# Narrower score and gate matmuls on TensorE, and one wait less, in a fused MoE, recurrence and attention kernel

**Profiler page.** The page is one execution under the profiler, slowest core; times in us unless marked ns, Lnnn a source line. Parts: engine busy times, 40 slices in busy tenths (PEclk is TensorE's granted clock), DMA queues, the critical chain, the costliest instruction groups (busy, mean ns, idle before and its releaser), DMA issues.

```text
span 442.4 us, 13043 instructions
## 1 busy us (share of the span) xinstructions
PE 416.9 (94%) x4550; PEld 307.7 (70%) x4550; DVE 292.5 (66%) x983; ACT 249.1 (56%) x869; POOL 85.5 (19%) x366
## 2 busy tenths in 40 slices
PE   2999999899999999999999999899999999999994
PEld 1788778668777677777766666656766677777772
DVE  5786566765765675565665766538664999985662
ACT  3551745644644654573575536756567647556882
POOL 7320311321321231141232121211121000000000
PEclk9999999999999999999999999999999999999998
DMA  8510000000000000000000000000000100100001
GB/s 304 191 18 7 6 1 1 1 1 1 1 2 1 1 2 1 2 1 1 1 0 1 4 1 3 0 2 2 2 2 4 26 2 4 27 4 4 15 17 25
DMA packets 11222, 7.70 MB, mean 17 GB/s; under 512 B 8983, under 2 KB 10263, under 8 KB 11159
## 3 DMA queue, kind: packets, MB, share of 16 engines
q1 hardware_dynamic: 10727, 6.61, 4.8%
q10 hardware_dynamic: 432, 0.27, 0.3%
HBM read 5.39 MB, written 1.05 MB: 15 GB/s over the span
## 4 chain that ended last, share of the span: by engine, by line
PE 68%; ACT 12%; DVE 6%; issue 3%; POOL 0%; DVEq 0%; ACTq 0%
PE ybk L1066 15%; PE cbk L1234 12%; PE ybk L1190 6%; PE hid L1214 4%; DVE cbk L1560 4%; ACT dd L987 3%; ACT hb L913 3%; PE hid L1166 2%; ACT hs L992 2%; PE hid L1116 2%; PE hid L1091 2%; PE vbk L1214 2%; PE cbk L1238 1%; PE cbk L1166 1%; PE hid L1171 1%
## 5 line engine op out<-in xcount | busy, mean ns | idle before, releaser
L1234 PEld LDWEIGHTS cbk<-hs,rec 128*128 128x128 f32 x512 | 76.3, 188 | 65.6 <-ACT hs L992 60.9
L1560 DVE TENSOR_TENSOR_SCAN cbk<-dd 128x24 f32<-128x24 f32 x256 | 55.8, 218 | 95.9 <-ACT dd L987 92.4
L1234 PE MATMUL cbk<-hs,rec 128*128 128x8 f32 x512 | 93.7, 255 | 8.2 <-ACT hs L992 2.7
L803 POOL TENSOR_TENSOR dd<-hs,leak 128x8 f32<-128x8 f32 x256 | 55.4, 216 | 228.4 <-ACT hs L992 225.6
L1066 PE MATMUL ybk<-hg,down 128*128 128x256 f32 x352 | 95.9, 397 | 0.6 <-DVE hg L1439 0.6
L992 ACT ACTIVATE hs<-cbk 128x8 f32<-128x8 f32 x256 | 45.3, 177 | 66.7 <-DVE cbk L1560 66.0
L987 ACT ACTIVATE dd<-cbk 128x8 f32<-128x8 f32 x256 | 46.3, 181 | 56.9 <-PE cbk L1234 56.0
L1214 PE MATMUL hid<-xsp,up 128*128 128x256 f16 x510 | 70.5, 277 | 0.3 <-DVE lg L1378 0.3
L1066 PEld LDWEIGHTS ybk<-hg,down 128*128 128x128 f32 x352 | 60.5, 191 | 6.0 <-DVE hg L1439 1.1
L1214 PEld LDWEIGHTS hid<-xsp,up 128*128 128x128 f16 x510 | 49.9, 108 | 6.7 <-issue 0.9
L1439 DVE TENSOR_TENSOR hg<-hb,hid 128x512 f32<-128x512 f32 x50 | 33.7, 676 | 3.0 <-PE hid L1052 2.7
(11 more groups left out here) (240 smaller groups left out, 647.0 us busy)
## 6 DMA issues: line engine op xcount, KB each, us to landing
qz<-up_in SPq DMA_DIRECT2D x3, 512.0 KB, 7.2
out_dram<-silu SPq DMA_DIRECT2D x4, 256.0 KB, 2.9
x<-x_in SPq DMA_DIRECT2D x7, 128.0 KB, 8.9
down<-down_in SPq DMA_DIRECT2D x1, 768.0 KB, 9.4
att<-att_in SPq DMA_DIRECT2D x1, 743.0 KB, 10.0
down<-down_in SPq DMA_DIRECT2D x1, 640.0 KB, 6.1
kp<-mrow SPq DMA_DIRECT2D x32, 4.0 KB
qz<-rows SPq DMA_DIRECT2D x32, 2.0 KB, 1.8
```

The source lines that it names most:

```text
L803: tts(dd[:, t % ZR, 1, :, 2], hs[:, t, :], leak[:, 0:1].broadcast_to([P, B]), ALU.mult).then_inc(decay, 1)
L1234: pe.matmul(cbk[c % 2][:, o:o + B], wh, hs[:, t, :], start=False, stop=True, skip_group_check=True).then_inc(gate_pre, 1)
L1560: nc.vector.tensor_tensor_scan(vps[chunk_of(t) % 2], dd[:, t % ZR, 0].rearrange("p b o -> p (b o)"), dd[:, t % ZR, 1].rearrange("p b o -> ...
```

**Old kernel.**

- median of 3 runs: 444.29 us
- profiled execution, its own time: 444.19 us
- its span in the profile: 442.4 us
- TensorE matmuls (PE): 416.9 us busy, 94%, 4550 instructions
- weight loads (PEld): 307.7 us, 70%
- VectorE (DVE): 292.5 us, 66%
- ScalarE (ACT): 249.1 us, 56%
- GpSimd (POOL): 85.5 us, 19%
- chain that ended last: PE 68%, ACT 12%, DVE 6%, issue 3%

**Reference program.**

```python
def _L0_cond_ref(x, t_emb, router_W, router_bias, w1, w3, w2, W1e, W2e):   # E, K = 8, 2
    shared = jax.nn.silu(xf @ w1) * (xf @ w3) @ w2
    s = jax.nn.sigmoid((jnp.concatenate([xf, tf], axis=-1) @ router_W).astype(jnp.float32))
    _, topk_idx = jax.lax.top_k(s + router_bias, K)
    ...
    h = jax.nn.gelu(jnp.einsum('nc,ech->enh', xf, W1e), approximate=False)
    y = jnp.einsum('enh,ehc->enc', h, W2e)
    routed = jnp.einsum('ne,enc->nc', combine, y)
    return ((shared + routed) / (N_SHARED + K)).reshape(Bb, Tt, C)
...
# L1: a second mixture of the same kind, 2 shared experts of 256, 8 routed of 128
...
def step(h, z_t):                                                         # L2, 256 steps
    gate = jax.nn.sigmoid(h @ Wh.T + z_t @ Wz.T + b)
    h_new = jnp.tanh(h * leak + gate * z_t)
    return (h_new, h_new)
...
# L3: 16 heads of 8, causal, one more key and value from the image vector
scores = jnp.einsum('bhqd,bhkd->bhqk', q, k) / jnp.sqrt(jnp.float32(HDIM))
scores = jnp.where(causal[None, None], scores, jnp.float32(MASK_OUT))
...
attn = jax.nn.softmax(scores, axis=-1)
out = jnp.einsum('bhqk,bhkd->bhqd', attn, v)
out = out @ c_proj_w + c_proj_b
...
x = x + _L0_cond_ref(...); x = x + _L1_cond_ref(...)
x = x + _L2_cond_ref(...); x = x + _L3_cond_ref(...)
```

**Patch.**

`tiling` now gives the half-used blocks of S the shape (128, 64) and GT the shape (128, 32); S computes only the keys that `keys_of` counts (64 for the last block of tiles 0 and 2) and no longer waits for the keys of tile t + 1 in even tiles; GT multiplies with 16 columns of gates where it had 128, most of them zeros, and the array g2 shrinks and isn't zeroed. The planner runs with the new shapes and needs, so it may order every engine's work differently.

```diff
 def tiling(key):
 
     k = key[0]
+    if k == "S":
+        return (P, P) if keys_of(key[1], key[4]) == P else (P, QT)
     if k == "AV":
         return (P if key[1] else QT), HP
-    return (P, HP) if k in ("MT", "VI") else (P, QT) if k == "V" else (P, P)
+    return (P, HP) if k in ("MT", "GT", "VI") else (P, QT) if k == "V" else (P, P)
...
                         add(("S", t, b, gg, kb), True, (("MT", t, p), "dma", "pe"),
                             (("YE", NC - 1, 1), "dve", "act"),
-                            *([(("K", t + 1, 2 * gg + 1), "act", "pe")] if t % 2 == 0 else []),
...
-        g2 = sb("g2", [P, 2, 2, P], F16)
+        g2 = sb("g2", [P, 2, 4, 2 * E], F16)
...
-            nc.gpsimd.memset(gt[:], 0.0)
-            nc.gpsimd.memset(g2[:], 0.0).then_inc(pool_set, 1)
+            nc.gpsimd.memset(gt[:], 0.0).then_inc(pool_set, 1)
...
-                        m = pe.matmul(hk[:, i * P:i * P + P], g2[:, l, i, :], id16[:], start=True, stop=True)
+                        m = pe.matmul(hk[0:2 * E, i * P:i * P + P], g2[:, l, i, :], id16[:], start=True, stop=True)
...
                 elif kind == "S":
                     _, t, b, gg, kb = key
-                    o = QT * (t % 2)
-                    if t % 2 == 0:
-                        pe.wait_ge(act_done, nth["act", ("K", t + 1, 2 * gg + 1)])
+                    ks, o = keys_of(t, kb), QT * (t % 2)
...
-                        m = pe.matmul(hk[:, i * J * QT:(i + 1) * J * QT], kp[:, g, b, kb * P:kb * P + P],
+                        m = pe.matmul(hk[0:ks, i * J * QT:(i + 1) * J * QT], kp[:, g, b, kb * P:kb * P + ks],
...
-                        m = pe.matmul(hk[:], cz[:],
+                        m = pe.matmul(hk[0:ks, :], cz[:, 0:ks],
```

More of the change, by code:

```diff
@@ L341, in schedule @@
                 found.append((at, eng, number[key], family))
-        assert found, "no unit can start"
+        assert found, (soon, {q: v[0] for q, v in queues.items()})
         t0, eng = min(f[:2] for f in found)
```

**After the run.** Run time went up by 1.3%.

The changed kernel takes 450.1 us, the median of 4 runs (449.6 to 450.64), against 444.24 us for the kernel before, run beside it: a ratio of 1.0133, with a 95% interval of 1.0115 to 1.0150, and 5.9 us more. The profiled execution took 447.85 us, 2.3 us less than that median, with a span of 446.1 us. Its mean clock was 0.996 of full speed, where the timed runs had 0.989 to 0.993; the trace therefore shows 3.7 us of the loss (446.1 less 442.4), and the last pair of experiments looks for the rest.

The account below looks back on a forecast made before the run. The recurrence sets the pace until its last step at about 340 us, then TensorE bounds: 444.3 + 0.3 (recurrence) + 2.5 (tile 2's scores) - 1.0 (dropped wait) = 446.1 us; predicted 446.0 us, range 442.3 to 450.0 us.

Parts of the forecast that it names:

- the price of one change of tile shape: On TensorE, a narrow unit among full ones costs 0.16 us going in and 0.08 us going out, 0.24 us in all.
- the recurrence: Before about 340 us, 16 gate units and most of tile 0's scores sit where fillers give way: plus 0.3 us.
- the dropped wait: Tile 2's scores needn't wait for tile 3's keys; an earlier start brings little where TensorE is full: minus 1 us.
- Tile 2's scores: In the stretch TensorE bounds, 16 narrow units at 0.24 us make 3.8 us, cut to about 2.5 us.
- the strongest way to be faster: Freed scores of tiles 0 and 2 fill filler slots of 298 to 340 us: 442 us; chance of faster 0.24.

Follow-up runs that it names:

- the last pair of experiments: 16 filler matmuls added in TensorE's three last waits, to the changed kernel (448.45 us) and to the kernel before (444.01 us).

**Why the prediction was wrong, and what the change costs.**

Slower was forecast, at 446.0 us; the measured time is 450.1 us. The direction was right, and so was the price of one change of tile shape. But four steps of the sum failed: 2.5 us from the new order that the planner makes and 1.65 us from the clock at the end weren't in it, the recurrence was put too low, and the dropped wait was counted as a gain that it doesn't bring.

**The main cause.** The half-used score blocks became (128, 64) tiles among (128, 128) ones. With only the instructions narrowed and every engine's order left as it was, the kernel took 449.97 us against 444.26 us, as much as the whole change. Laid over the trace of before, that kernel was 2.60 us behind until tile 2's scores began at about 377 us and 5.75 us behind once they had ended. A narrow unit between full ones costs 0.22 us: the engine loads no weights for 0.16 to 0.21 us in front of it and for 0.30 us behind it, while between full units they are loaded under the matmul that runs, and its matmuls start 0.10 us late going in and 0.10 us late going out. The Trainium skill says in "TensorEngine Tiling (Array Packing)", section "Key Properties", that a change of tiling mode drains the engine, and these gaps in the trace agree. The costs don't add up freely: the narrow instructions cost 5.7 us in the old order and 3.4 us in the new one, which itself costs 2.5 us. Both figures hold what an early fall of the clock at the end takes (below).

**Tile 2's scores, forecast at 2.5 us.** The prediction took 16 units at 0.24 us each, less something for units that stand together. They measured 3.15 us in the old order (a delay of 2.60 to 5.75 us, 0.20 us each). In the order of the changed kernel they measured 1.8 us (0.30 us ahead of the same order with full instructions before they began, 1.51 us behind it after them). So the term was 0.7 us too high for that order. Of its parts, 0.16 us for going in and 0.08 us for going out measured 0.10 us each, with 0.02 us more in the unit itself; their sum was right (0.24 forecast, 0.22 measured). Laid over the full instructions unit by unit, 12 of the 16 cost 0.22 us or more in the old order and 7 cost 0.21 us or more in the new one. Of the other nine, four stand behind a matmul of another partial shape, and at the other five the engine waited for something else with full instructions too.

**The recurrence, forecast at 0.3 us.** Narrow gates and tile 0's scores were to hide in the time of the filler matmuls. Against full instructions in the same new order, the changed kernel's lead of 0.60 us at the first step became a lag of 0.09 us at the last: 0.16 us by the gates and 0.53 us by tile 0's scores, 0.7 us in all. In the old order, where nothing is planned for them, the gates cost 1.3 us and tile 0's scores 1.0 us. Eight of tile 0's 16 units did hide there and delayed nothing, as forecast; the step failed at the others, which had less room behind them and cost up to 0.26 us each.

**The dropped wait, forecast at minus 1 us.** It brings nothing. The changed kernel without the wait and the kernel with full instructions and the wait have the same order on every engine, and with the wait kept no score matmul stood idle for the key writes. The step failed because a wait that the text names was taken for one that binds; the trace of before never showed the engine waiting for the key writes in front of a score.

**The new order, not in the sum.** With full instructions and only the planner told of the new shapes, the kernel took 446.72 us, 2.5 us more than before. In its trace 1.3 us of this stand at the last recurrence step, although the recurrence began 1.85 us earlier, and 0.9 us behind it. With only the gates narrow and planned as such the kernel took 442.14 us, 2.1 us less than before: its order ran some 60 to 80 matmuls ahead of the last step that had stood behind it, and the stretch behind it held 3.5 us less work for TensorE. The prediction had named this as the strongest way to be faster, for the scores, but its sum treated the order as fixed. Which decision of the planner loses the 2.5 us stays open.

**The clock at the end, not in the sum.** Near the end TensorE works in short pieces between waits of 0.5 to 0.8 us. In the profiled execution of the changed kernel the clock is at its full level (2.4 GHz) up to the last projection, whose pair takes 1.10 us. In the profiled executions of two variants (narrow instructions in the old order, 449.97 us, and the scores' part of the change alone, 449.09 us) it falls to half (1.2 GHz) after that thin work and before the projection, whose pair then takes 2.04 and 2.05 us. With fillers in those waits the changed kernel's median fell from 450.1 to 448.45 us, at a mean clock of at least 0.999 where it had been 0.989 to 0.993; the kernel before stayed at 444.0 us. The Trainium skill says in "TensorE: Matmul & The Clock Gate", section "What's actually happening", that a monitor sets this clock by how busy the engine has lately been; the fillers' effect on the changed kernel agrees. That the fall came before the projection in the changed kernel's own timed runs is inferred from their clocks, as its only trace has the late fall. The longer pair accounts for 0.94 us of the 1.65 us; where the rest went, and why the kernel before is spared, isn't shown.

Together: 2.5 us by the order, 1.5 us by the narrow instructions in that order and 1.65 us by the early fall of the clock make 5.6 of the 5.9 us. The 1.5 us are 0.7 us in the recurrence and 1.8 us in tile 2's stretch, less the 0.6 us that came from not zeroing the gate array any more and 0.4 us won back between the two. Of these 0.4 us, 0.24 us are a change of shape saved, where tile 0's last narrow scores stand right in front of the (128, 64) matmuls of the V projection; no run shows where the rest comes from.

**What to carry to other kernels.**

Don't narrow a matmul to the rows it needs when its neighbours use the full array: here the columns streamed stayed the same, and each narrow unit between full ones cost 0.22 us on TensorE, while the padded one had cost nothing extra. When a generated order changes, run the new order with the old instructions and the old order with the new instructions before explaining anything, since the order alone moved this kernel by plus 2.5 us, and another order, made for narrow gates, came with minus 2.1 us. Before counting a dropped wait as a gain, look for it among the waits that the trace shows, or see whether the planned order changes without it.

**What the runs showed of the hardware that wasn't expected.**

Going back from a narrow (128, 64) unit to full ones costs as much as going in, 0.10 us each, though the planner charges 0.165 us for going in and 0.08 us for going back. A pair of narrow score matmuls takes 0.40 or 0.41 us where a full pair takes 0.38 us, with the same 256 columns each, but only behind a matmul of another shape: the one pair that directly follows a narrow unit takes 0.38 us too, so the difference belongs to the change of shape.

```profile
342.24 0.38 PE L1164 MATMUL cbk<-qz,kp 128*64 128x256 f16 x2
```

A thin end can lose its clock before its last instructions: the last projection's pair took 1.10 us at the full clock and 2.04 us at half, and 16 filler matmuls in waits that were there anyway bought 1.65 us in the slower kernel and nothing in the faster one.
